# Attention and experts on one core: scores with the keys on the partitions, in groups of eight heads

### What does this kernel compute?

```python
def _layernorm(x, axis=-1, eps=1e-05):
    m = jnp.mean(x, axis=axis, keepdims=True)
    v = jnp.var(x, axis=axis, keepdims=True)
    return (x - m) / jnp.sqrt(v + eps)
...
# x (2, 1024, 128), 16 heads of 64; one key head and one value head; 8 experts, top 2; float32
    q = x @ Wq
    kv = x @ Wkv
    k, v = jnp.split(kv, 2, axis=-1)
    q = q.reshape(b, n, NUM_HEADS, DIM_HEAD).transpose(0, 2, 1, 3)
    pos = rope_pos(n, DIM_HEAD, x.dtype)
    q = apply_rope(pos, q)
    k = apply_rope(pos, k)
    q = q * scale
    sim = jnp.einsum('bhid,bjd->bhij', q, k)
    sim = jnp.where(causal, neg, sim)
    sim = sim - jnp.max(sim, axis=-1, keepdims=True)
    attn = jax.nn.softmax(sim, axis=-1)
    out = jnp.einsum('bhij,bjd->bhid', attn, v)
    return out.transpose(0, 2, 1, 3).reshape(b, n, INNER) @ Wo
...
    probs = jax.nn.softmax(router_logits, axis=-1)
    routing_weights, selected = jax.lax.top_k(probs, TOP_K)
    for e in range(E):
        ye = xt @ expert_w[e].T + expert_b[e]
        out = out + ye * comb[:, e:e + 1]
...
    h = _layernorm(x) * (1 + ca) + sa
    x = x + ga * attention(h)
    h = _layernorm(x) * (1 + cb) + sb
    return x + gb * experts(h)
```

### Which lines change?

The scores are computed with the keys on the partitions. A unit is one block of 128 keys against 128 queries of eight heads: 1,024 columns in two PSUM banks, the even heads from partitions 0 to 63 and the odd heads from 64 to 127. There are 144 units. The maxima come from a pass of their own, with queries and keys rounded, in the old layout; they are turned, spread over a tile of one nonzero row for each head (`shift`), and added to the scores by a matmul with ones. The exponential then has no bias and no row sum. GpSimd masks the diagonal blocks and adds the probability blocks up over the key blocks; TensorE sums over the partitions. The probabilities feed the value products as they are, 256 columns in a matmul. Queries and keys are projected and rotated in the turned layout, half a tile's heads at a time, and 16 transfers put the halves of the heads in place. The gates are multiplied into the output and expert weights once. All loops are written out; each engine walks one list of stages.

```diff
+def key_blocks(G):
+    j = tile_of(G)
+    return [j] + list(range(j))
+def product_order(G):
+    n = len(key_blocks(G))
+    return list(range(1, n)) + [0]
...
+def max_jobs(p):
+    width = (p // 2 + 1) * T
+    jobs = []
+    if width > BANK:
+        jobs += [(0, BANK, i, i + 1) for i in range(PAIRS)]
+    c0 = 0 if width <= BANK else BANK
+    n = BANK // (width - c0)
+    return jobs + [(c0, width, i, min(i + n, PAIRS)) for i in range(0, PAIRS, n)]
...
+    for p in range(1, PARTS):
+        jobs = [("max", p, m) for m in range(len(max_jobs(p)))]
+        if p <= 2:
+            during[2 * p - 2] += jobs
+        else:
+            half = len(jobs) // 2
+            during[2 * p - 3] += jobs[:half]
+            during[2 * p - 2] += jobs[half:]
+        at(after, 2 * p - 2, "mT", p)
...
+            def feed(t, h):
+                sp.wait_ge(q_sum, Q_SUM["q", t, h])
+                if t >= 2 and h == 0:
+                    sp.wait_ge(scores, FIRST_UNIT[4 * (t - 1)])
+                    sp.wait_ge(q_cast, 2 * (t - 1))
+                for c in range(4):
+                    for half in range(2):
+                        row = (c % 2) * DH + half * HALF
+                        first = 4 * h + c // 2
+                        for b in range(B):
+                            sp.dma_start(qT[row:row + HALF, t % 2, b, first:first + 3:2, :],
+                                         q_cos[c * HALF:(c + 1) * HALF, h, :, half, b, :]).then_inc(q_fed[h], 16)
...
+            def unit(G, i):
+                p, g, kb, u = G // 2, G % 2, key_blocks(G)[i], FIRST_UNIT[G] + i
+                j, b = divmod(p, 2)
+                if i == 0:
+                    wait_taken(pe, ("mT", p))
+                    pe.wait_ge(k_sum, j + 1)
+                    for h in range(2):
+                        pe.wait_ge(q_fed[h], 256 * (j + 1))
+                if u >= 2:
+                    pe.wait_ge(probs, u - 1)
+                to = S[u % 2]
+                for e in range(2):
+                    rows = slice(e * DH, (e + 1) * DH)
+                    nc.tensor.matmul(to[:, e * BANK:(e + 1) * BANK], ones_r[rows, :],
+                                     shift[rows, p % 2, 4 * g:4 * g + 4, :].rearrange("p n t -> p (n t)"),
+                                     start=True, stop=False)
+                for c in range(2):
+                    for e in range(2):
+                        rows = slice(e * DH, (e + 1) * DH)
+                        last = nc.tensor.matmul(
+                            to[:, e * BANK + c * 2 * T:e * BANK + (c + 1) * 2 * T], kT[rows, b, kb * T:(kb + 1) * T],
+                            qT[rows, j % 2, b, 4 * g + 2 * c:4 * g + 2 * c + 2, :].rearrange("p n t -> p (n t)"),
+                            start=False, stop=(c == 1))
+                last.then_inc(scores, 1)
+            def pv(G):
+                p, g = G // 2, G % 2
+                j, b = divmod(p, 2)
+                to, filled = take(("pv", G))
+                order = product_order(G)
+                for at, i in enumerate(order):
+                    u, kb = FIRST_UNIT[G] + i, key_blocks(G)[i]
+                    source = P[u % RING]
+                    if len(order) == 1:
+                        pe.wait_ge(summed, SUMMED[u])
+                        source = P_sum[:, p % 2, g, :]
+                    elif i == 0:
+                        pe.wait_ge(masked, MASKED_AT[G])
                     else:
+                        pe.wait_ge(probs, u + 1)
+                    for c in range(2):
+                        for e in range(2):
+                            last = nc.tensor.matmul(
+                                to[e * DH:(e + 1) * DH, c * 2 * T:(c + 1) * 2 * T], v_sb[:, b, kb, :],
+                                source[:, e * BANK + c * 2 * T:e * BANK + (c + 1) * 2 * T],
+                                start=(at == 0 and c == 0), stop=(at == len(order) - 1 and c == 1))
+                    last.then_inc(products, 1)
...
-            def qk(j, s, b, h):
-                if h == 0:
-                    pe.wait_ge(qT_ready, s + 1)
-                if not (isinstance(s, int) and s < 1):
-                    pe.wait_ge(probs[h], s)
-                width = blocks(j) * T
-                at, pieces = score_chunks(j)
-                for c0, c1 in pieces:
-                    nc.tensor.matmul(S[h][:, at + c0:at + c1], qT[b][:, h, :], k_stack[:, 0, b, c0:c1],
-                                     start=True, stop=False)
-                    nc.tensor.matmul(S[h][:, at + c0:at + c1], qT[b][:, h, :], k_stack[:, 1, b, c0:c1],
-                                     start=False, stop=(c1 < width))
-                nc.tensor.matmul(S[h][:, at + width - T:at + width], ident_bf[:], mask_bf[:],
-                                 start=False, stop=True).then_inc(scores[h], 1)
...
+            def scores_for_max(p, m):
+                j, b = divmod(p, 2)
+                c0, c1, i0, i1 = max_jobs(p)[m]
+                if m == 0:
+                    pe.wait_ge(q_cast, p + 1)
+                    pe.wait_ge(k_cast, j + 1)
+                    if p == 0:
+                        pe.wait_ge(masks_ready, 1)
+                to, filled = take(("max", p, m))
+                width = c1 - c0
+                last_chunk = c1 == (j + 1) * T
+                for n, i in enumerate(range(i0, i1)):
+                    for e in range(2):
+                        rows = slice(e * DH, (e + 1) * DH)
+                        at = e * BANK + n * width
+                        last = nc.tensor.matmul(to[:, at:at + width], q_r[rows, p % 2, i, :], k_r[rows, b, c0:c1],
+                                                start=True, stop=not last_chunk)
+                    if last_chunk:
+                        for half in range(2):
+                            for e in range(2):
+                                rows = slice(e * DH, (e + 1) * DH)
+                                at = e * BANK + n * width + width - T
+                                last = nc.tensor.matmul(to[:, at:at + T], ident_half[rows, half, :],
+                                                        mask_half[rows, half, :], start=False, stop=(half == 1))
+                last.then_inc(filled, 1)
...
+                elif name == "mT":
+                    p = stage[1]
+                    if len(max_jobs(p)) > PAIRS:
+                        pe.wait_ge(max_ready, p - 7)
+                    else:
+                        wait_taken(pe, ("max", p, len(max_jobs(p)) - 1))
+                    to, filled = take(stage)
+                    nc.tensor.transpose(to[:, 0:T], max_neg[:, p % 2].rearrange("p e n -> p (e n)"), ident_sb[:])\
+                        .then_inc(filled, 1)
+                elif name == "sums":
+                    p = stage[1]
+                    pe.wait_ge(summed, SUMS_BEFORE[2 * p + 2])
+                    to, filled = take(stage)
+                    for i in range(4):
+                        for c in range(4):
+                            g, e = divmod(c, 2)
+                            last = nc.tensor.matmul(to[c * 32:(c + 1) * 32, 0:T], column[:, i, :],
+                                                    P_sum[:, p % 2, g, e * BANK + i * T:e * BANK + (i + 1) * T],
+                                                    start=(i == 0), stop=(i == 3))
+                    last.then_inc(filled, 1)
...
+                elif name == "rT":
+                    p = stage[1]
+                    pe.wait_ge(recips_spread, p + 1)
+                    to, filled = take(stage)
+                    for g in range(2):
+                        for i in range(4):
+                            n = 4 * g + i
+                            last = nc.tensor.transpose(to[:, n * T:(n + 1) * T],
+                                                       recips_wide[:, n].rearrange("p e d -> p (e d)"), ident_sb[:])
...
-            def exponential(j, s, b, h, turned):
-                act.wait_ge(least_ready[h], s + 1)
-                if turned is not None:
-                    act.wait_ge(*turned)
-                width, at = blocks(j) * T, score_chunks(j)[0]
-                nc.scalar.activation(P[h][:, 0:width], S[h][:, at:at + width], ACT.Exp,
-                                     bias=least[:, h:h + 1], scale=-1.0,
-                                     accum_out=sums[b][:, h:h + 1]).then_inc(probs[h], 1)
+            def exponential(G, i):
+                u = FIRST_UNIT[G] + i
+                act.wait_ge(scores, u + 1)
+                if u >= RING:
+                    act.wait_ge(products, PRODUCT[u - RING])
+                    act.wait_ge(summed, SUMMED[u - RING])
+                elif u == RING - 2:
+                    act.wait_ge(wo_scaled, 1)
+                elif u == RING - 1:
+                    act.wait_ge(we_scaled, 1)
+                nc.scalar.activation(P[u % RING][:], S[u % 2][:], ACT.Exp, scale=SCALE).then_inc(probs, 1)
...
+                elif name == "pv":
```

(229 more changed lines are left out.)

1405 lines of the change are left out of this document (552 added, 853 removed).

### Where does the old version spend its time?

One profiled execution on the slowest core, in us unless ns is written; L12 is line 12 of the kernel. 1 busy time (PEld: TensorE's weight loads), 2 busy tenths in 40 slices (PEclk: granted clock), 3 DMA queues, 4 the chain that ended last, 5 costly groups with the idle time before them and its releaser, 6 DMA issues.

```text
span 634.6 us, 18632 instructions
## 1 busy us (share of the span) xinstructions
PE 608.1 (96%) x5768; PEld 514.6 (81%) x5768; DVE 459.2 (72%) x1402; ACT 394.8 (62%) x1066; POOL 215.9 (34%) x528
## 2 busy tenths in 40 slices
PE   4699999999999999999999999999999999999997
PEld 3477777887787789998898888888888888888883
DVE  4668798688867886677766676866676756676667
ACT  2478588577656664667746676746676656666622
POOL 3256454545444533344332343232232210011011
PEclk9779999999999999999999999999999999999999
DMA  9312111111001100001000001000001000000000
GB/s 215 105 51 68 35 50 51 35 43 36 33 32 36 36 32 27 26 33 36 25 19 26 25 26 35 27 18 26 17 27 34 18 18 26 17 26 26 0 11 17
DMA packets 29339, 22.85 MB, mean 36 GB/s; under 512 B 7000, under 2 KB 28896, under 8 KB 29280
## 3 DMA queue, kind: packets, MB, share of 16 engines
q1 hardware_dynamic: 29136, 22.10, 11.2%
q10 hardware_dynamic: 144, 0.00, 0.0%
HBM read 4.27 MB, written 1.05 MB: 8 GB/s over the span
## 4 chain that ended last, share of the span: by engine, by line
PE 88%; DVE 7%; issue 2%; ACT 1%; DMA 1%; POOL 0%; SPq 0%; DVEq 0%; ACTq 0%
PE o_ps L478 21%; PE bankA L441 11%; PE S L423 10%; PE S L421 10%; PE bankB L441 8%; PE bankA L519 4%; PE o_ps L462 4%; PE q_ps L404 3%; PE o_ps L467 3%; PE S L425 3%; PE q_ps L408 2%; PE q_ps L405 1%; PE bankB L495 1%; DVE least L817 1%; DMA wmod_sb<-wmod_dram 1%
## 5 line engine op out<-in xcount | busy, mean ns | idle before, releaser
L817 DVE TENSOR_REDUCE least<-S 128x1 f32<-128x128 f32 (+7 forms) x256 | 192.1, 750 | 52.6 <-PE S L425 49.8
L704 ACT ACTIVATE P<-S,least 128x128 f32<-128x128 f32 (+7 forms) x256 | 190.3, 744 | 30.5 <-DVE least L817 18.6
L478 PE MATMUL o_ps<-PT,v_sb 128*64 128x128 f32 x2304 | 154.8, 279 | 0.0
L421 PE MATMUL S<-k_stack,qT 128*128 128x512 f32 (+3 forms) x384 | 152.1, 396 | 0.1
L478 PEld LDWEIGHTS o_ps<-PT,v_sb 128*64 128x64 f32 x2304 | 123.4, 137 | 15.7 <-issue 0.6
L696 ACT COPY PT<-bankA 128x512 f32<-128x512 f32 (+3 forms) x192 | 98.6, 514 | 58.9 <-PE bankA L441 58.1
L423 PE MATMUL S<-k_stack,qT 128*128 128x512 f32 (+3 forms) x384 | 129.2, 344 | 0.0
L1220 POOL TENSOR_TENSOR rope_cos<-rope_cos,rope_sin 128x128 f32<-128x128 f32 x112 | 51.8, 462 | 180.9 <-DVE rope_sin L921 180.7
L441 PE MATMUL bankA<-ident_sb,P 128*128 128x128 f32 x640 | 103.4, 276 | 2.3 <-ACT k_stack L750 1.1
L678 ACT COPY recip_cols<-q_ps 128x128 f32<-128x128 f32 x128 | 34.1, 266 | 103.0 <-PE q_ps L408 101.4
L830 DVE COPY PT<-bankB 128x256 f32<-128x256 f32 (+2 forms) x176 | 92.0, 523 | 1.9 <-PE bankB L441 1.7
(11 more groups left out here) (141 smaller groups left out, 829.9 us busy)
## 6 DMA issues: line engine op xcount, KB each, us to landing
q_feed<-q_split SPq DMA_DIRECT2D x128, 128.0 KB, 2.0
out_dram<-out_sb SPq DMA_DIRECT2D x14, 64.0 KB, 1.6
x_sb<-x_dram SPq DMA_DIRECT2D x2, 384.0 KB, 5.3
wq_sb<-wq_dram SPq DMA_DIRECT2D x1, 512.0 KB, 4.1
wo_sb<-wo_dram SPq DMA_DIRECT2D x1, 512.0 KB
we_sb<-expert_w_dram SPq DMA_DIRECT2D x1, 512.0 KB
wmod_sb<-wmod_dram SPq DMA_DIRECT2D x1, 384.0 KB, 4.0
x_sb<-x_dram SPq DMA_DIRECT2D x2, 128.0 KB, 2.6
```

What stands on the lines that cost most here:

```text
L421: nc.tensor.matmul(S[h][:, at + c0:at + c1], qT[b][:, h, :], k_stack[:, 0, b, c0:c1], start=True, stop=False)
L478: last = nc.tensor.matmul(o_out[h * DH:(h + 1) * DH, :], v_sb[:, b, k, :], PT[b][h][:, k * T:(k + 1) * T], start=(k == 0), stop=(k == nb - 1))
L704: nc.scalar.activation(P[h][:, 0:width], S[h][:, at:at + width], ACT.Exp, bias=least[:, h:h + 1], scale=-1.0, accum_out=sums[b][:, h:h + 1 ...
L817: nc.vector.tensor_reduce(least[:, h:h + 1], S[h][:, at:at + width], AX.X, ALU.min)\
```

### How fast was the old version?

| | |
|---|---|
| time, median of 3 runs | 635.47 us |
| the profiled execution, span | 634.6 us |
| TensorE matmuls, busy | 608.1 us (96%), 5768 records |
| TensorE weight loads, busy | 514.6 us (81%) |
| VectorE busy | 459.2 us (72%) |
| ScalarE busy | 394.8 us (62%) |
| GpSimd busy | 215.9 us (34%) |
| chain of waits, share of TensorE | 88% |

### Did it help?

The edit cost 19.0% of the run time.

The kernel after takes 756.26 us (median of 4 runs, 754.17 to 757.43), the one before 635.13 us beside it: ratio 1.1896, 95% interval 1.1863 to 1.193. It is 121 us slower; the forecast was 540 us.

What follows compares the result with a forecast made beforehand. TensorE was taken to bound the kernel: 280 us for 144 units, some 75 for the maxima and about 155 for other stages make 510, plus some 30 for start, end and waits: 540 us, range 485 to 625.

Steps and rivals of the forecast that it cites:

- TensorE's work is about 510 us: TensorE in all: 280 us for 144 units, some 75 for the maxima with masks, about 155 for the other stages.
- 75 us for the pass for the maxima: TensorE's added pass for the maxima: 147,456 rounded columns, 35 to 70 us, with its masks some 75.
- 155 for the other stages: TensorE's projections, experts, output product, sums and turns of reciprocals: about 155 us together.
- 0.85 us for the scores and for the value products: TensorE, each unit: 0.85 us of scores and 0.85 of value products in wide matmuls, with 0.24 of shift 1.94 us.
- 134 ns for 128 columns: Profile row before: a float32 matmul of 128 columns where two run side by side on halves of the array's columns.
- two halves of the rows run side by side: Float32 matmuls on two halves of TensorE's rows, into separate banks, were taken to run side by side.
- the strongest way to a slower kernel: Row halves not side by side: scores 123 us more, shift and maxima some 65, near 720 us; slower in all 0.14.
- TensorE bounds the kernel: Whole kernel: TensorE had 88% of the chain of waits and 608 of 634.6 us busy, so its time was summed.
- some 30 for start, end and waits: Whole kernel: some 30 us added to TensorE's 510 us of work, giving 540.
- GpSimd comes out under TensorE: GpSimd near 390 us, about 2.35 an addition; late groups some 19 us against TensorE's 22, perhaps holding it up in places.
- 340 were forecast: VectorE's work in the whole kernel: near 340 us, under TensorE's.

### Why was the prediction wrong?

**The main cause.** The new kernel asks for less of TensorE but does not keep it fed. Its idle time went from 26.5 to 181 us, and with the waits came a granted clock of 0.902 on average, from 0.99. The largest single part is how the rotated queries are put in place: 16 transfers for half a tile, 0.60 us of SyncE's issue each, 0.64 us apart, 20 us in a row for a tile, while ScalarE waits at their rounding (69 us in all) and holds back the copies that TensorE needs. With eight transfers of twice the bytes instead of 16, and nothing left out, the kernel took 709.2 instead of 756.3 us; with eight for the first two tiles and one for half a tile from the third on (what the other transfers carry is left out, so most heads of those tiles keep older queries), 702.2 us. With VectorE's reductions for the maxima cut to 8 columns as well it took 677.2 us, and with GpSimd's additions from the third block of a group on cut to 8 columns as well 656.1 us. So 54 us belong to the transfers, 25 to the maxima on VectorE, 21 to the additions on GpSimd, each in that order; of these only the 47 us of the eight wide transfers were shown with all of the computation kept. That is 100 of the 121 us that the change lost, and no one of them is the whole.

**That TensorE's work is about 510 us: right in the total.** Its pieces at the full clock, as the chain of waits after shows them, come to an estimated 512 us: 144 units of 1.10 us and their value products of 0.89 (286), the pass for the maxima (about 54: a pair of rounded 512-column matmuls 0.235, four mask matmuls 0.135), 16 times each of query projection 1.98, experts 1.72, output product 2.02, turned reciprocals 1.06 and sums 1.1 (126), and some 46 for the rest. Part of that agreement is luck. The forecast had 75 us for the pass for the maxima and 155 for the other stages, where about 54 and 172 came out. And its 0.85 us for the scores and for the value products has no working: the row it stands beside, 134 ns for 128 columns, gives 1.07 us for 1,024 columns and 63 us more in the sum. The wide matmuls of 256 columns did turn out cheaper by the column, 0.86 and 0.89 us.

**That two halves of the rows run side by side: right.** Four score matmuls of 256 float32 columns take 0.86 us, two at a time on the two halves of the rows, so what was named as the strongest way to a slower kernel, 720 us if they do not, did not happen. The kernel became slower in a way that was not named.

**That TensorE bounds the kernel, so that the sum is one of TensorE time: this is the step that failed.** It rests on the profile before, in which TensorE was busy for 96% of the span and every step of the loop had independent work at hand between a hand-over and its use. The change replaced that loop by one written-out list. The forecast allowed "some 30 for start, end and waits". Measured are 181 us of idle time and some 59 us more of busy time than the 512 at the full clock: 240 us instead of 30, which is the distance from 540 to the profiled 752.5. One pair of stretches shows the clock's part: 24 records of the value products took 5.34 us at a granted clock of 0.50, after 17.4 us in which TensorE had been busy for 3.7, and as many took 2.77 us at 1.00 a little later.

**The transfers were not priced.** There are 256 of them where there were 128, and before each had a whole step to itself. The queue may not begin before the last scores of two tiles earlier have read the buffer, and the queries are needed one group later, 8 to 20 us; 32 issues need 20. An issue costs 0.60 us whether it carries 32 KB or 64, so the count and not the bytes was the term to write down.

**That GpSimd comes out under TensorE: right in size, and it still costs.** It is busy for 375 us (forecast 390) and an addition takes 2.36 us (2.35). With 84 of the additions cut to 8 columns and all else in place the kernel took 739.5 us, 17 us less; it does not set the pace. VectorE is busy for 396 us where 340 were forecast; some 25 us of it are in small operations that lasted ten times as long as before, told under what was not expected.

**The experiments' own expectations** held for the eight wide transfers and for the thin additions alone, and missed elsewhere. With one transfer for half a tile from the third tile on 650 us were expected and 721.6 measured, since the first two tiles kept all of theirs and, once the transfers were gone, VectorE's maxima and the sums stood next in the same places. With the rounding and the pass for the maxima put a group later, 660 to 710 us were expected and 733.1 measured: TensorE's wait for the sums' copy fell from 52.7 to 11.9 us, and its waits for the maxima ahead of that pass rose from 28.3 to 43.3. With the reductions cut to 8 columns the waits for the maxima were to go, 42 to 67 us with them; they fell from 46.6 to 22.3 us and the kernel gained 25.

**What stays open.** With all three cut, 656.1 us are left, 21 above the kernel before and 116 above the forecast: 99 us of idle time and the low clock. The places that the trace names first are the first 100 us, in which TensorE is busy for 65 where it was busy for 81 before, and once a tile the order in which VectorE rotates the queries and forms the experts' weights ahead of the maxima. That reading is from the trace; no run changed only that order, and none changed the clock alone.

### What carries over to other kernels?

A sum of the busiest engine's work forecasts the time only while the order of the work keeps that engine fed; when a change replaces the order, write down for each hand-over what comes before it in every queue and how long until its result is used. Count the transfers that one queue issues in a row and multiply by the issue time, before looking at bytes. An engine that walks one list in order passes a late input on to everything behind it: here a late rounding of queries held back a copy of sums that had nothing to do with it, and TensorE waited 52.7 us for such copies in all.

### What did the runs show that was not expected?

VectorE's smallest operations between SBUF tiles came to last many times as long as before. Groups by line and shape after:

```profile
L914 DVE TENSOR_TENSOR top_w<-e_sorted,e_rec 128x4 f32<-128x4 f32 x7 | 15.9, 2267 | 0.2
...
L921 DVE TENSOR_TENSOR comb<-comb_k 128x16 f32<-128x16 f32 x7 | 11.4, 1631 | 0.2
```

Before, the same two took 162 and 179 ns. The timelines of VectorE and GpSimd at one of them:

```profile
437.95 2.35 DVE L914 TENSOR_TENSOR top_w<-e_sorted,e_rec 128x4 f32<-128x4 f32 x1
```

```profile
437.93 2.35 POOL L1040 TENSOR_TENSOR q_cos<-q_cos,q_sin 128x1024 f32<-128x1024 f32 x1 [6.71 <-DVE q_sin L846]
```

A multiplication of 4 columns that starts while GpSimd adds 1,024 columns ends with it. (The one of 16 columns, at 441.63 us, lasts 2.21 us and ends with GpSimd's first addition of a group, L1000.) The reductions that read PSUM are not touched: 1,223 ns for 1,024 columns, 1,214 before. The Trainium skill ("GPSIMD Engine Reference", Specifications) states that GpSimd's SBUF interfaces are shared with VectorE, with contention for VectorE's operations that have two SBUF inputs; the trace agrees, and shows that the small operation can lose the whole length of the long one. The two together took 27 us of VectorE's time (15.9 + 11.4) in seven calls each, in front of the maxima; at the means of before they would have taken 2.4. Cutting 84 of GpSimd's additions to 8 columns hardly helped them (12.1 + 11.4 us), because the operations beside them are the addition of the query rotation and the first addition of a group, which stayed whole. What the kernel would gain with these moved apart no run shows.
